# Maximum rows issued by ScalarE, gates by SyncE, and row buffers of a whole sequence in a two-layer attention and expert kernel

## The diff under test

- ScalarE issues the four maximum-row DMAs of a tile, one in each of four slots; SyncE issues the gate store and the gate loads.
- A kind of rows (top queries, top keys, bottom queries, bottom keys) is stored once with its three parts, by one DMA instead of three that repeat parts; the repetition moves to the loads.
- QT and KT have two buffers of a whole sequence (four tiles) instead of three of two tiles. Top queries and bottom keys are loaded in 12 DMAs per sequence, the other two kinds in 3 each.
- The normalization of x into xn moves from GpSimd to ScalarE (four activations per sequence).
- The sum of the two expert halves and the silu product move from GpSimd to VectorE; ScalarE copies one half instead of two.
- The second layer keeps its normalized rows in xk, a tile of its own, and x_all takes the place of x1_all.

```diff
-RING = 3
-PAIR = 2 * P
+RING = 2
+RTL = 4
+RTX = RTL * P
+WT = 1
+WX = WT * P
...
-        QT = sb("QT", [P, RING, NJ * PAIR], BF16)
-        KT = sb("KT", [P, RING, NJ * PAIR], BF16)
+        QT = sb("QT", [P, RING, NJ * RTX], BF16)
+        KT = sb("KT", [P, RING, NJ * RTX], BF16)
...
# SyncE
             def store_rows(K, kind):
-                side = kind % 2
                 sp.wait_ge(split_step, 14 * K + (4, 11, 7, 14)[kind])
-                of = (parts, parts2)[kind // 2][:, side]
-                for at, a, b in (((0, 0, 3), (3, 0, 2), (5, 0, 1)), ((0, 0, 3), (3, 1, 3), (5, 2, 3)))[side]:
-                    sp.dma_start(qk_dram[K % 2, kind, at:at + b - a].rearrange("n p s -> p n s"),
-                                 of[:, a:b, :]).then_inc(rows_stored[kind], 16)
...
+                sp.dma_start(qk_dram[K % 2, kind].rearrange("n p s -> p n s"),
+                             (parts, parts2)[kind // 2][:, kind % 2, :, :]).then_inc(rows_stored[kind], 16)
+
+            def load_rows(n, kind):
+                if n >= RING:
+                    sp.wait_ge(ex_psum, NU * RTL * (n - RING + 1))
+                sp.wait_ge(rows_stored[kind], 16 * (n + 1))
+                m, base = (QT, KT)[kind % 2], HALF * (kind // 2)
+                for at, a, b in (((0, 0, 3), (3, 0, 2), (5, 0, 1)), ((0, 0, 3), (3, 1, 3), (5, 2, 3)))[kind % 2]:
+                    r0, r1 = base + HD * at, base + HD * (at + b - a)
+                    of = qk_dram[n % 2, kind, a:b].rearrange("n (d j) s -> (n d) j s", d=HD)
+                    if kind in (0, 3):
+                        for w in range(RTL // WT):
+                            sp.dma_start(woven(m, r0, r1, n, w), of[:, :, WX * w:WX * w + WX]).then_inc(rows_loaded[kind][n % RING], 16)
+                    else:
+                        sp.dma_start(ring(m, r0, r1, n), of).then_inc(rows_loaded[kind][n % RING], 16)
...
-                if l % NU == 4 and 0 <= t < TILES:
-                    sp.wait_ge(ms_emptied, filled("nm", t))
-                    for h in range(NH):
-                        x0 = P * (t % 2) + BLK * h
-                        sp.dma_start(plain(QT, NMROW, AROW, t // 2 % RING)[:, :, x0:x0 + BLK],
-                                     nmT[12 * h:12 * h + 12, :]).then_inc(nm_rows, 16)
                 if 0 <= k + 1 < B:
...
+                    for kind, stored, loaded in ((0, 29, 33), (2, 35, 38), (1, 41, 43), (3, 46, 49)):
+                        if l == stored:
+                            store_rows(k + 1, kind)
+                        if l == loaded:
+                            load_rows(k + 1, kind)
                     if l == 49:
...
+                        sp.wait_ge(ms_emptied, filled("gT", k + 1))
+                        sp.dma_start(gate_dram[(k + 1) % 2], gT[(k + 1) % 2][0:NE0, :]).then_inc(gate_stored, 16)
+                    if l in (52, 54, 57):
+                        gates_in(k + 1, (52, 54, 57).index(l))
                 if 0 <= k < B:
+                    if l in (10, 18, 22, 30, 35):
+                        gates_in(k, 3 + (10, 18, 22, 30, 35).index(l))
...
# GpSimd
-                if was and l == 0:
-                    pool.wait_ge(f_tanh, k)
-                    pool.tensor_scalar(th[:, :], th[:, :], 1.0, None, ALU.add).then_inc(th_one, 1)
...
-                    pool.tensor_tensor(sg[:, :], th[:, :], fA[:, :], ALU.mult).then_inc(sg_ready, 1)
...
-                if 0 <= k + 2 < B and l == 56:
-                    normalize(k + 2)
-                if now and l == 62:
-                    pool.wait_ge(ff_taken, 2 * k + 2)
-                    pool.tensor_tensor(fA[:, :], fA[:, :], fB[:, :], ALU.add).then_inc(f_sum, 1)
...
# TensorE
-                if u == 0:
-                    pe.wait_ge(top_loaded[t % (2 * RING)], 16 * (t // (2 * RING) + 1))
-                    pe.wait_ge(keys_loaded[t // 2 % RING], 16 * (t // 2 // RING + 1))
+                if n % (RTL * NU) == 0:
+                    rows_in(t, (0, 1))
...
# ScalarE
+                if 4 <= l % NU < 4 + NH and 0 <= t < TILES:
+                    h = l % NU - 4
+                    if h == 0:
+                        act.wait_ge(ms_emptied, filled("nm", t))
+                    x0 = P * (t % RTL) + BLK * h
+                    act.dma_start(ring(QT, NMROW, AROW, t // RTL)[:, :, x0:x0 + BLK],
+                                  nmT[12 * h:12 * h + 12, :]).then_inc(nm_rows, 16)
...
-                if nxt and l == 49:
-                    act.wait_ge(ms_emptied, filled("gT", k + 1))
-                    act.dma_start(gate_dram[(k + 1) % 2], gT[(k + 1) % 2][0:NE0, :]).then_inc(gate_stored, 16)
-                if nxt and l in (52, 54, 57):
-                    gates_in(k + 1, (52, 54, 57).index(l))
-                if now and l in (10, 18, 22, 30, 35):
-                    gates_in(k, 3 + (10, 18, 22, 30, 35).index(l))
+                if 0 <= k + 2 < B and l in (56, 57, 58, 60):
+                    normalize(k + 2, (56, 57, 58, 60).index(l))
...
# VectorE
+                if now and l == 60:
+                    dve.wait_ge(fB_taken, k + 1)
+                    wait(dve, f_tanh, k)
+                    dve.tensor_tensor(fA[:, :], FA[:, :], fB[:, :], ALU.add).then_inc(f_sum, 1)
+                if was and l == 1:
+                    dve.wait_ge(f_tanh, k)
+                    if k >= 2:
+                        dve.wait_ge(ms_emptied, filled("so", k - 2))
+                    dve.scalar_tensor_tensor(sg[:, :], th[:, :], 1.0, fA[:, :], ALU.add, ALU.mult).then_inc(sg_ready, 1)
```

More of the change, by code:

```diff
@@ L41 @@
 V_AT = (9, 10, 12, 13)
+BY_HEAD, BY_TOKEN = "p (q x s) -> p q x s", "p (q s x) -> p q x s"
 LN_EPS = 1e-5
@@ L70, in sem @@
             return ctx.enter_context(nc.semaphore(name))
-        x_all = sb("x_all", [P, TILES, D + 1])
-        x1_all = sb("x1_all", [P, TILES, D])
+        x_all = sb("x_all", [P, TILES, D])
         ident = sb("ident", [P, P])
@@ L127, in build @@
         nt = sb("nt", [P, TILES])
+        nmr = sb("nmr", [P, TILES])
         xn = sb("xn", [P, TPB, D])
@@ L182, in build @@
         row_to = sb("row_to", [P, TILES], U32)
+        xk = sb("xk", [P, TILES, D + 1])
         Tt0 = sb("Tt0", [P, CG, P])
@@ L288, in build @@
         ff_psum = sem("ff_psum")
-        ff_taken = sem("ff_taken")
+        fB_taken = sem("fB_taken")
         f_sum = sem("f_sum")
         f_tanh = sem("f_tanh")
-        th_one = sem("th_one")
         sg_ready = sem("sg_ready")
         valsT_ready = sem("valsT_ready")
-        top_loaded = [sem(f"top_loaded{n}") for n in range(2 * RING)]
-        keys_loaded = [sem(f"keys_loaded{n}") for n in range(RING)]
+        rows_loaded = [[sem(f"rows_loaded{kind}{r}") for r in range(RING)] for kind in range(4)]
         rows_stored = [sem(f"rows_stored{n}") for n in range(4)]
-        bottom_loaded = [sem(f"bottom_loaded{n}") for n in range(RING)]
         gate_loaded = [sem(f"gate_loaded{n}") for n in range(3)]
@@ L397, in build, with ring, woven @@
                 MS_ORDER["nm", TPB * k + l // NU - 1] = len(MS_ORDER)
[L399 to L403, removed]
+        def ring(m, r0, r1, n):
+            return m[r0:r1, n % RING, :].rearrange("p (j x) -> p j x", j=NJ)
+        def woven(m, r0, r1, n, w):
+            return m[r0:r1, n % RING, :].rearrange("p (w j x) -> p w j x", w=RTL // WT, j=NJ)[:, w, :, :]
         def filled(what, n):
@@ L460, in _ @@
             xv = d["x"].rearrange("(t p) d -> p t d", p=P)
-            sp.dma_start(x_all[:, 0:TPB, 0:D], xv[:, 0:TPB, :]).then_inc(s_x0, 16)
+            sp.dma_start(x_all[:, 0:TPB, :], xv[:, 0:TPB, :]).then_inc(s_x0, 16)
             for to, of in W0_LOADS:
@@ L464, in _ @@
             for a, b in ((4, 12), (12, 22), (22, 32)):
-                sp.dma_start(x_all[:, a:b, 0:D], xv[:, a:b, :]).then_inc(s_x, 16)
+                sp.dma_start(x_all[:, a:b, :], xv[:, a:b, :]).then_inc(s_x, 16)
             sp.wait_ge(rows_set, 1)
@@ new lines, in gates_in @@
+            def gates_in(K, i):
+                n = 8 * K + i
+                if n >= 3:
+                    eo = 2 * ((n - 3) % 8) + 1
+                    sp.wait_ge(ff_psum, NX * ((n - 3) // 8) + eo + 2)
+                if i == 0:
+                    sp.wait_ge(gate_stored, 16 * K + 16)
+                sp.dma_start(xg[n % 3][:, :, :],
+                             gate_dram[K % 2, 2 * i:2 * i + 2, :].rearrange("e s -> (e s)").partition_broadcast(P))\
+                    .then_inc(gate_loaded[n % 3], 16)
@@ L652, in _ @@
                                    pattern=[[-1, P]], channel_multiplier=1).then_inc(s_pool0, 1)
[L654 to L666, removed]
             pool.memset(g18[:, :, NE0:NE0 + 2], 0.5).then_inc(s_pool0, 1)
@@ L702, in split @@
                     if K:
-                        pool.wait_ge(rows_stored[side], 3 * 16 * K)
+                        pool.wait_ge(rows_stored[side], 16 * K)
                     pool.tensor_copy(h, f[:, :]).then_inc(split_step, 1)
@@ L717, in reorder @@
                 if K and part == 0:
```

(83 more changed lines are left out.)

52 lines of the change are left out of this document (8 added, 44 removed).

## The program it belongs to

```python
xn = layernorm(x)                                   # no scale, no shift
qkv = (xn @ Wqkv.T + bqkv).reshape(B, 16, S, 24)    # 16 heads of 8
q, k, v = split(qkv, 3)
attn = softmax(q @ k.T / sqrt(8))
s = (attn @ v).reshape(B, S, 128) @ Wo.T + bo
gate = softmax(xn @ centroids.T + expert_biases)    # 16 experts, the best two kept
routed = sum_e g_topk[e] * (xn @ Wr[e].T + br[e])
g = xn + routed + (xn @ (Ws[0] + Ws[1]).T + bs[0] + bs[1]) / 2
x = x + s * silu(g)
# second layer: layernorm, a gated state-space mixer with a convolution, top-1 experts of capacity 512
```

## The kernel as it stood

| | |
|---|---|
| time, median of 3 runs | 1113.92 us (1112.79 to 1117.59) |
| the profiled execution: time, span | 1110.22 us, 1108.4 us |
| TensorE matmul busy | 817.0 us (74%) |
| VectorE busy | 669.8 us (60%) |
| ScalarE busy | 538.8 us (49%) |
| GpSimd busy | 549.1 us (50%) |
| granted TensorE clock, mean | 0.876 |

### Its profile

How to read it: one execution, slowest core, us unless ns; L and a number is a source line. 1 busy time by engine, 2 the same in 40 slices (tenths; PEclk the granted TensorE clock), 3 DMA queues, 4 the chain that set the end, 5 groups by cost and what they waited for, 6 DMA issues and landing times.

```text
span 1108.4 us, 18410 instructions
## 1 busy us (share of the span) xinstructions
PE 817.0 (74%) x6570; PEld 399.5 (36%) x6570; DVE 669.8 (60%) x1245; ACT 538.8 (49%) x1043; POOL 549.1 (50%) x661
## 2 busy tenths in 40 slices
PE   1288698698796996987986986574487556888891
PEld 1032132132232322321321321462255344777681
DVE  5656466466565664664674771558989835343337
ACT  1216455465463563654653666343365453666452
POOL 2749257356375573583592522286346762212222
PEclk9999699699898797896996999586789967999996
DMA  6697937838838659469269300100000387787332
GB/s 191 158 196 170 164 83 197 128 106 199 122 133 187 85 152 192 79 171 172 79 169 166 88 30 1 10 1 1 1 0 0 87 228 199 204 253 209 106 93 76
DMA packets 198893, 135.45 MB, mean 122 GB/s; under 512 B 73353, under 2 KB 185890, under 8 KB 198690
## 3 DMA queue, kind: packets, MB, share of 16 engines
q1 hardware_dynamic: 187298, 96.45, 40.8%
q10 hardware_dynamic: 9472, 33.82, 10.6%
q0 software_dynamic: 2048, 4.21, 1.0%
HBM read 97.79 MB, written 36.27 MB: 121 GB/s over the span
## 4 chain that ended last, share of the span: by engine, by line
PE 42%; DVE 18%; issue 14%; POOL 13%; DMA 9%; ACT 4%; SPq 1%; DVEq 0%; ACTq 0%; POOLq 0%
PE AV L981 9%; PE MX L943 8%; DMA Tt<-k_scratch 4%; PE FF L971 4%; DVE nmax L1628 3%; POOL xg L751 3%; DMA gate_scratch<-gT 3%; POOL xs_scratch L899 3%; PE MX L1230 2%; DVE U L1852 2%; PE MX L1129 1%; POOL parts L721 1%; PE MX L1292 1%; PE MB L990 1%; PE MA L1222 1%
## 5 line engine op out<-in xcount | busy, mean ns | idle before, releaser
L1628 DVE TENSOR_REDUCE nmax<-MX 128x1 f32<-128x512 f32 x512 | 334.6, 683 | 231.1 <-PE MX L943 229.5
L1344 ACT ACTIVATE E<-EX 128x512 f32<-128x512 f32 x512 | 289.4, 598 | 260.0 <-PE EX L956 243.2
L956 PE MATMUL EX<-QT,KT 51*128 51x512 bf16 x512 | 190.7, 421 | 62.5 <-issue 46.1
L943 PE MATMUL MX<-KT,QT 48*128 48x512 bf16 x512 | 193.5, 423 | 51.2 <-DVE nmax L1628 27.7
L751 POOL TENSOR_TENSOR xg<-xg,xnT 128x512 f32<-128x512 f32 x128 | 162.2, 1276 | 13.3 <-DMA xg<-gate_scratch 13.3
L981 PE MATMUL AV<-E,vp 128*32 128x512 f32 x1024 | 148.8, 655 | 1.0 <-ACT E L1344 1.0
L971 PE MATMUL FF<-xg,w_r 64*128 64x512 f32 x256 | 134.0, 603 | 7.5 <-POOL xg L751 6.7
L972 PE MATMUL MA<-xg,w_r 64*128 64x512 f32 x256 | 134.5, 605 | 0.0
L943 PEld LDWEIGHTS MX<-KT,QT 48*128 48x128 bf16 x512 | 48.4, 114 | 218.7 <-DVE nmax L1628 144.9
L782 POOL TENSOR_TENSOR vals<-OT,rden 128x128 f32<-128x128 f32 x32 | 13.1, 409 | 212.3 <-DVE rden L1636 212.3
L915 POOL DMA_INDIRECT moe_scratch<-route_buf,row_to x32 | 31.2, 974 | 111.9 <-DVE route_buf L1922 104.6
(11 more groups left out here) (287 smaller groups left out, 1468.1 us busy)
## 6 DMA issues: line engine op xcount, KB each, us to landing
xg<-gate_scratch ACTq DMA_DIRECT2D x64, 512.0 KB, 4.5
Tt<-k_scratch SPq DMA_DIRECT2D x16, 1024.0 KB, 8.7
qk_scratch<-parts SPq DMA_DIRECT2D x32, 384.0 KB, 4.8
qk_scratch<-parts SPq DMA_DIRECT2D x32, 256.0 KB, 4.8
eab<-ea_scratch SPq DMA_DIRECT2D x16, 512.0 KB
QT<-qk_scratch SPq DMA_DIRECT2D x32, 192.0 KB, 5.4
QT<-qk_scratch SPq DMA_DIRECT2D x16, 384.0 KB, 7.7
KT<-qk_scratch SPq DMA_DIRECT2D x16, 384.0 KB, 6.7
```

Of the source, the lines that this page charges most:

```text
L943: pe.matmul(MX[n % 2][:, :], head(QT, 0, NROW, t, h)[:, P * c:P * c + P], plain(KT, 0, NROW, t // 2 % RING)[:, :, x0:x0 + BLK], start=True ...
L956: pe.matmul(EX[n % 2][:, :], head(KT, HALF, AROW, t, h)[:, P * c:P * c + P], plain(QT, HALF, AROW, t // 2 % RING)[:, :, x0:x0 + BLK], star ...
L1344: act.activation(E[:, a % 2, h, :], EX[n % 2][:, :], ACT.Exp, scale=float(HD) ** -0.5).then_inc(e_ready, 1)
L1628: dve.tensor_reduce(nmax[t % 2][:, :, :].rearrange("p h c -> p (h c)")[:, u:u + 1], MX[G % 2][:, :], AX.X, ALU.max, negate=True).then_inc( ...
```

## Expected

TensorE was taken to set attention's pace, except where work shares SyncE's queue. Removing 54 us of waits, less 13 for issues, 12 for late gates and 3 at the start, gave 26 us less: 1088 us, range 1062 to 1114.

## On the chip

Slower: a run takes 5.5% more time than it did.

The changed kernel takes 1177.05 us (median of 4 runs, 1171.41 to 1187.15) against 1115.76 us for the kernel before beside it: a ratio of 1.055, 95% interval 1.046 to 1.064. It is slower by some 61 us. The profiled execution took 1187.15 us, the longest of the four, and its span of 1185.0 us is 76.6 us above that of before; shares of a loss are read from it, the size of the loss from the medians.

A forecast was written before the change was run, and what follows sets the result against it.

The forecast's parts named there:

- 54 us from waits that would go: Attention hand-overs: TensorE's waits for maximum rows and ScalarE's for the gate store, about 7.8 us each, gone over seven sequences.
- 13 us for ScalarE's issues: ScalarE's queue in attention: 128 maximum-row issues of 0.71 us cost an estimated 0.4 us per tile on the path, 13 us.
- 12 + 3 us for late gates: Gates near or after the first expert's slot: 1 to 3 us per sequence, about 12 us, and some 3 at the start.
- The sign: Whole kernel: faster by over 0.5% at chance 0.80, within 0.5% at 0.08, slower by over 0.5% at 0.12.
- Stores carry half the bytes, and rows are loaded in advance: Row stores and loads: half the store bytes and a whole sequence's rows loaded in advance, with no separate size given.
- a wait of 38.0 us: Score matmuls at hand-overs: waits for late maximum rows in seven places, ended by ScalarE issuing them without large loads.
- ScalarE's wait of 2.25 us for the gate store: Each hand-over: ScalarE waits 2.25 us for the gate store; the change takes this wait away.
- VectorE's two added operations: VectorE: about 1 us per sequence less what GpSimd's chain saves, taken as nil.
- The strongest way to the slower side: Fourth maximum row late, 1.5 us at each of 32 tiles; gates 5 us late in eight sequences; time 1148 us.

## Afterwards

### Why the prediction was wrong

It named 1088 us, a gain of 26 us: 54 us from waits that would go, less 13 us for ScalarE's issues and 12 + 3 us for late gates. Measured were 1177.05 us, a loss of 61 us (ratio 1.055). The sign was wrong. Two terms failed, the 54 us and the 12 + 3 us, and both for one reason: the loads of a whole sequence, put between the stores in SyncE's queue, were counted as relief and not as time.

The main cause is the chain of row stores and row loads in SyncE's single queue, which the change made longer than the time there is for it. Each of the four kinds of rows is stored, waited for and loaded back before SyncE reaches the gates. The change put two things between these stores: loads of a whole sequence (768 KB instead of 384 KB per kind), and, because a store holds its parts once only, three or twelve DMAs of 24, 16 and 8 rows per kind instead of one or two of 48. From the first store to the start of the last kind's load pass 38.2 us (before: 28.3 us), and to the issue of the gates 49.1 us. Either part taken out alone gives most of the loss back: with only half a sequence loaded between the stores the kernel took 1136.6 us (ratio 1.014, chain 33.2 us), with the old repeating stores and loads of 48 rows 1132.3 us (ratio 1.009, chain 42.8 us). The two gains (0.041 and 0.046 of a ratio of 1.055) would sum to more than the loss, as both bring the gates back near the slot that needs them; the two were not run together. The traces account for each. With half loads, attention starts 12.6 us earlier (60.88 instead of 73.51 us) and the 32.7 us of waits for gated inputs are gone: 45 us, against a gain of 0.041, or 46 us. With 48 rows, 4.3 us at the start, 28.4 us of waits for gated inputs and 15.5 us of waits for maximum rows make 48 us, against 0.046, or 52 us. Some of the late start is not the chain's: 3.9 of the 20.8 us come before the first store, mostly from the larger KT, which takes 13.71 instead of 10.30 us to fill.

Point by point:

- **"Stores carry half the bytes, and rows are loaded in advance" was counted as relief.** This is the step that failed. The half was true (HBM writes fell by 12.6 MB), but the stores were not what the chain waited for. The first two stores of a sequence land in 2.6 to 2.9 us; the other two, each right behind the three DMAs of a whole-sequence load, in 9.5 to 11.2 us. Behind the twelve DMAs of top queries a store lands soon, but their issue had already taken 9 us. The load in advance is in the same queue as the store that must follow, and so ahead of it.
- **Gates late by 1 to 3 us per sequence, and 3 us at the start.** The mechanism was right and the size far off. The expert matmul waited 2.1 to 10.6 us at seven places, 32.7 us in all, and attention began 20.8 us later. The sum had twelve loads before the gates, but left out the other twelve and the two store waits of 10 us, since it never added up the chain from the first store on.
- **The maximum rows, issued at once in a queue of their own, would end a wait of 38.0 us.** At the tile of the wait they were issued at once, within 4 us of nmT, and the wait was 49.0 us. (Where TensorE waits for gates, ScalarE's exponentials hold the third and fourth row back and the last is issued 6 to 14 us after nmT.) What delays them is the load of a whole sequence's top keys in flight: the last row lands 9.3 to 10.8 us after its issue at the six tiles where this load begins with it or up to 1.1 us before it, and 1.9 to 3.4 us at the other 26. With the issue of the rows alone moved to ScalarE, in the kernel before, the kernel gained 9 us of 1121 (ratio 0.992): the waits at the hand-over shrank to 2.5 us or less, and new ones of 2.5 to 5.7 us came up a tile earlier, where SyncE's order had put the rows ahead of its loads. The Trainium skill, "DMA: Bandwidth & Descriptors", section "Issuing engines are not separate DMA queues", says that DMAs issued by SyncE and ScalarE run on the same 16 DMA engines; the trace agrees with that.
- **ScalarE's wait of 2.25 us for the gate store would go, 16 of the 54 us.** It did go, and TensorE's waits for exponentials fell from 13.7 to 3.0 us, by 11 us.
- **13 us for ScalarE's 128 issues.** An issue took 0.74 us, and the waits of ScalarE's exponentials put down to issue sum to 16.9 us from 140 to 740 us, in a stretch in which the exponentials waited 250.3 us for TensorE. That these issues are not the cause is borne out by the 9 us gained when they alone were moved.
- **VectorE's two added operations, taken as nil.** TensorE's wait for the negated maxima was 32.2 us instead of 25.1, but 24.5 and 26.2 us in the kernels with half loads and with 48 rows, which have the same two operations. Nothing here speaks against the nil.
- **The strongest way to the slower side** had the fourth maximum row too late at every tile and the gates 5 us late. The second half was close. The first came true otherwise: from 140 us on, six long waits (7.4 to 8.9 us), one per sequence, and two of 0.4 us.

Two explanations were tried first and fell. That the loads are slow since they move in whole rows of 16 KB: cut into pieces of 1 KB, the kernel took 1209.8 us (ratio 1.080) and the chain grew to 51.7 us. That the gates only had to leave the queue: issued by ScalarE again, the kernel took 1190.1 us (ratio 1.065), and the waits moved to the maximum rows, 82.0 us instead of 49.0.

Why loads of 24, 16 and 8 rows take longer than one of 48 can be seen in part. Windows of the changed kernel, from the issue of the load of bottom queries at 296.6 us; the last two numbers of a row are the DMA engines' mean busy share (it can exceed 1) and GB/s, of all DMAs together, the store behind the load included:

```profile
296.60:298.00 1.40, 1.40 (x12) 0.78 (x11) 0.54 (x1) 0.51 (x2) 1.40 (x2) 1.00 1.35 328
298.00:300.00 2.00, 0.72 (x6) 0.11 (x2) 1.97 (x5) 1.18 (x3) 2.00 (x3) 1.00 1.24 164
300.00:302.00 2.00, 1.74 (x14) 0.55 (x14) 2.00 (x7) 0.60 (x1) 2.00 (x3) 1.00 0.90 76
302.00:304.00 2.00, 2.00 (x14) 1.09 (x14) 1.59 (x4) 1.40 (x3) 1.74 (x6) 1.00 0.52 87
304.00:306.00 2.00, 2.00 (x15) 0.47 (x11) 1.25 (x2) 1.23 (x3) 0.52 (x1) 1.00 0.50 92
306.00:308.00 2.00, 1.92 (x13) 0.80 (x12) 1.54 (x3) 1.45 (x3) 0.00 (x0) 1.00 0.34 89
308.00:310.00 2.00, 2.00 (x15) 0.69 (x15) 1.30 (x3) 1.42 (x3) 0.00 (x0) 1.00 0.19 50
```

And of the kernel with loads of 48 rows, from the same load, issued at 276.5 us:

```profile
276.60:278.60 2.00, 2.00 (x11) 0.22 (x9) 0.69 (x1) 1.09 (x2) 2.00 (x3) 0.50 0.99 182
278.60:280.60 2.00, 2.00 (x12) 1.02 (x10) 0.00 (x0) 0.00 (x0) 2.00 (x2) 0.67 1.05 172
280.60:282.60 2.00, 1.28 (x8) 0.33 (x6) 1.95 (x4) 1.68 (x3) 0.36 (x2) 1.00 0.71 96
282.60:284.60 2.00, 1.18 (x10) 0.27 (x10) 2.00 (x7) 0.60 (x1) 1.33 (x2) 1.00 1.02 289
284.60:286.60 2.00, 2.00 (x16) 0.99 (x14) 1.60 (x4) 0.84 (x2) 0.98 (x5) 1.00 0.29 102
```

Both begin with the engines busy. The loads of 24, 16 and 8 rows then have a tail, from 302 us to their landing at 308.1 us, in which half of the engines or fewer work; over the run, all three have landed 9.9 to 11.5 us after the first issue; the load of 48 rows keeps the engines busier and lands after 7.5 to 8.5 us, with twice the bytes of store behind it. The Trainium skill, "DMA: Bandwidth & Descriptors", section "Why a DMA increments its semaphore by 16 and not by 1", has a rule for it: a DMA from SyncE or ScalarE uses the largest number of engines up to 16 that divides the slowest dimension of both sides, the lowest-numbered ones. By it, as an estimate, 24, 16 and 8 rows use 12, 16 and 8 engines, and the lowest eight get four of the 48 rows where an even split gives three. The falling share agrees with the direction, and the record of semaphore updates with the number: each such three-DMA load of the changed kernel has 38 updates, two of them within 1.7 us of the first issue and 36, which is 12 + 16 + 8, from 4.1 us on, and the load of 48 rows has 16. Which engine moved which rows is not in the trace.

Left open: how much of the gain with 48 rows is the even spread, and how much the smaller number of issues; both were undone together. Not run was the kernel with half loads and 48 rows at once. Of the 8.6 us lost after the last nmT copy, 7.5 us lie in the last tile, which ran at a granted clock of 0.50 instead of 1.00 (26.6 us instead of 19.1); why the clock stood lower there is open.

### What to carry to other kernels

When stores and the loads that depend on them share a queue, add up the whole chain, first store to last consumer, and compare it with the slots it has; a load in advance that stands between two stores lengthens it by its full transfer time. Saving bytes is worth nothing if the saving side was not what the chain waited for, and the cost may be more and narrower DMAs on the other side. Before small urgent DMAs are moved to another queue, look at what is in flight on the engines in the slots in which they run: another queue changes their place in the order of issue, not the engines they share, and the old place may have put them ahead of the large loads.

### What the runs showed of the hardware

- A load of 768 KB into 48 partitions, by three DMAs, held up a store behind it by 6.6 to 8.4 us (9.48 to 11.24 us against 2.86 us), and cutting it from 16 KB pieces to 1 KB pieces did not make it shorter. One DMA of 48 rows landed in 7.5 to 8.5 us, three of 24, 16 and 8 rows in 9.9 to 11.5 us.
- Four maximum rows of 3 KB each, in a queue without any large load, landed 1.9 to 3.4 us after the issue of the last of them, but 9.3 to 10.8 us after it where a 768 KB load of the other queue began with it or up to 1.1 us before it.
- The issue of a row load cost SyncE 0.3 us where the rows are whole, and mostly 0.6 to 0.9 us where they fall into pieces of 256 bytes or 1 KB: twelve of those are 9 us of a queue.
- TensorE's granted clock stood at 0.50 for 17 to 21 us around six of the seven long waits of the kernel before, and the score matmul that ended such a wait took 0.58 us instead of 0.40 us.
